# A decoder layer on one core: the first unit's maxima and values moved ahead of the attention loop

**Profile.** One profiled execution on the slowest core, in us unless ns is written; L12 is line 12 of the kernel. 1 busy time (PEld: TensorE's weight loads), 2 busy tenths in 40 slices (PEclk: granted clock), 3 DMA queues, 4 the chain that ended last, 5 costly groups with the idle time before them and its releaser, 6 DMA issues.

```text
span 1865.8 us, 27544 instructions
## 1 busy us (share of the span) xinstructions
PE 1753.6 (94%) x9204; PEld 853.6 (46%) x9204; DVE 1156.6 (62%) x2783; ACT 1151.5 (62%) x1554; POOL 891.5 (48%) x811
## 2 busy tenths in 40 slices
PE   5899999999999999999999999999999999999994
PEld 3444454454544445454543445445454444544453
DVE  5465647566475774746657575665656767375757
ACT  3566756666566765666656765666657676566653
POOL 2445445545544544556545454545545465544620
PEclk9899999999999999999999999999999999999997
DMA  5200000100200000010110000001020000000000
GB/s 166 46 13 1 1 12 1 24 12 13 57 1 12 1 18 7 1 35 1 46 24 1 12 1 24 1 1 35 1 57 1 2 1 24 12 1 1 1 12 12
DMA packets 96606, 32.32 MB, mean 17 GB/s; under 512 B 76304, under 2 KB 90704, under 8 KB 96464
## 3 DMA queue, kind: packets, MB, share of 16 engines
q1 hardware_dynamic: 96464, 30.56, 7.8%
HBM read 13.48 MB, written 4.19 MB: 9 GB/s over the span
## 4 chain that ended last, share of the span: by engine, by line
PE 75%; DVE 10%; ACT 7%; issue 5%; POOL 2%; DMA 0%; ACTq 0%; DVEq 0%; POOLq 0%; SPq 0%
PE attended L1290 21%; PE key_scores L1271 19%; PE misc L1200 7%; PE misc L1330 5%; PE max_scores L1249 5%; PE misc L1300 3%; PE misc L1370 2%; DVE relu L1934 2%; ACT relu L1648 2%; PE misc L1361 1%; PE misc L1434 1%; ACT probs L1657 1%; PE misc L1423 1%; PE misc L1205 1%; DVE row_stat L2225 1%
## 5 line engine op out<-in xcount | busy, mean ns | idle before, releaser
L1657 ACT ACTIVATE probs<-key_scores 128x1024 f32<-128x1024 f32 x512 | 524.2, 1024 | 481.0 <-PE key_scores L1271 401.8
L2429 POOL TENSOR_TENSOR prob_sum<-prob_sum,probs 128x512 f32<-128x512 f32 x383 | 491.7, 1284 | 151.3 <-ACT probs L1657 128.7
L1290 PE MATMUL attended<-probs,values 128*64 128x512 f32 x2048 | 557.7, 617 | 0.1
L1934 DVE CUSTOM_DVE_ANT_0 relu<-max_scores,relu 128x512 f32<-128x512 f32 x508 | 330.2, 687 | 330.3 <-PE max_scores L1249 329.2
L1271 PE MATMUL key_scores<-q_high,k_chain 64*128 64x512 f32 x2048 | 460.4, 446 | 13.0 <-ACT probs L1657 12.0
L1271 PEld LDWEIGHTS key_scores<-q_high,k_chain 64*128 64x128 f32 x2048 | 192.8, 185 | 453.2 <-issue 240.2
L1954 DVE TENSOR_TENSOR running_sum<-running_sum,probs 128x512 f32<-128x512 f32 x384 | 266.3, 693 | 11.1 <-ACT probs L1657 3.1
L1648 ACT ACTIVATE relu<-max_scores 128x1024 f32<-128x1024 f32 x254 | 259.0, 1020 | 21.5 <-PE max_scores L1249 15.8
L2425 POOL TENSOR_TENSOR prob_sum<-probs 128x512 f32<-128x512 f32 x64 | 82.1, 1283 | 359.0 <-PE misc L1300 352.3
L1249 PE MATMUL max_scores<-k_max,q_high 64*128 64x512 f32 x1016 | 210.2, 409 | 27.2 <-DVE row_max L1934 19.2
L1271 PE MATMUL key_scores<-q_low,k_chain 64*128 64x512 f32 x1024 | 204.3, 395 | 0.0
(11 more groups left out here) (435 smaller groups left out, 1929.0 us busy)
## 6 DMA issues: line engine op xcount, KB each, us to landing
k_chain<-k_chain SPq DMA_DIRECT2D x32, 256.0 KB, 3.7
shift_row<-row_max SPq DMA_DIRECT2D x512, 0.5 KB, 2.0
buf_a<-in_x SPq DMA_DIRECT2D x8, 512.0 KB, 4.0
k_max<-k_max SPq DMA_DIRECT2D x16, 256.0 KB, 3.4
x_in<-in_x SPq DMA_DIRECT2D x7, 512.0 KB, 4.2
out_x<-buf_b SPq DMA_DIRECT2D x7, 512.0 KB, 3.0
heads_out<-in_qkv_wT SPq DMA_DIRECT2D x1, 1536.0 KB, 10.0
wo<-in_o_wT SPq DMA_DIRECT2D x1, 1024.0 KB, 6.6
```

What stands on the lines that cost most here:

```text
L1290: tensor.matmul(attended[head * HD:(head + 1) * HD, :], values_of(b, g // 2)[:, kt, g % 2 * HD:(g % 2 + 1) * HD], prob_slot(u, kt, head), ...
L1657: scalar.activation(probs[(u * KT + kt) % len(probs)][:, :, :], key_scores[:, :, :], ACT.Exp).then_inc(S["exp"])
L1934: vector.tensor_tensor_reduce(out=relu_of(u, i)[:, head, :], in0=max_area(u, i)[:, head, :], in1=relu_of(u, i)[:, head, :], scale=1.0, sca ...
L2429: gpsimd.tensor_tensor(prob_sum[1][:, :], prob_sum[1][:, :], probabilities, ALU.add).then_inc(S["prob_sum1"])
```

**Starting point.**

| | us |
|---|---|
| median of 3 runs | 1867.39 |
| lowest, highest | 1863.63, 1867.97 |
| profiled execution, its own time | 1867.59 |
| profiled execution, span | 1865.8 |
| TensorE (PE) busy | 1753.6 (94%) |
| VectorE (DVE) busy | 1156.6 (62%) |
| ScalarE (ACT) busy | 1151.5 (62%) |
| GpSimd (POOL) busy | 891.5 (48%) |

**Task.**

```python
qkv = hidden_states @ qkv_w.T + qkv_b
xq, xk, xv = jnp.split(qkv, [H * D, H * D + KV * D], axis=-1)
scale = R_SOFTPLUS_0 / jnp.sqrt(jnp.float32(D)) * jax.nn.softplus(scaling)
xq = xq * scale[None, None, None, :]
scores = jnp.einsum('bhqd,bkhd->bhqk', xq, xk)
probs = jax.nn.softmax(scores.astype(jnp.float32), axis=-1).astype(xq.dtype)
out = jnp.einsum('bhqk,bkhd->bqhd', probs, xv)
```

**Patch.** The prologue now runs all eight maxima of unit 0, the four value projections of the first batch and the first two query projections before the loop begins; the loop begins at step 0 instead of step -14. Until the first attend, the misc banks are four (the attended bank and the running sum's are lent). The second unit's eight maxima run two to a step in steps 0 to 3, and the second part of the query weights is scaled and split in steps 0 and 1. For the first keys, k_max holds the first 512 keys and the second half less the first; ScalarE writes the one and VectorE the other from PSUM, and each is swapped by its own DMA. Some splits move between ScalarE and VectorE, and the softplus is cut into four stages.

```diff
@@ -89,6 +89,15 @@
     return u == 0 and i % 2 == 1
 
 
+def first_keys(b, half, c=None):
+    return (b, half) == (0, 0)
+
+
+def last_swap(b, half):
+
+    return (b, half, 1) if first_keys(b, half) else (b, half)
+
+
 def unit(u):
 
     t, p = divmod(u, PAIRS)
...
@@ -510,34 +517,71 @@
         plan.put("x_norm", 0, pair)
     for c in range(KC):
         plan.put_in_bank("x_T", 0, c)
+    plan.rings["misc"] = [5, 7, 2, 6]
     plan.put("x_stats", 1)
+    plan.put("softplus_a")
     plan.put("x_rstd", 1)
-    plan.put("softplus_a")
+    plan.put("softplus_b")
     for c in range(KC):
         plan.put("x_split", 0, c)
     for pair in range(NT // 2):
         plan.put("x_norm", 1, pair)
-    plan.put("split_k")
-    plan.put("softplus_b")
     for c in range(KC):
         plan.put_in_bank("x_T", 1, c)
+    plan.put("split_k")
+    plan.put("softplus_c")
+    for c in range(KC):
         plan.put("x_split", 1, c)
+    plan.put("split_v")
+    plan.put_in_bank("k_proj", 0, 0, 0)
+    plan.put("k_split", 0, 0, 0)
+    plan.put("k_diff", 0, 0, 0)
+    plan.put("max_swap", 0, 0, 0)
+    plan.put("softplus_d")
+    plan.put_in_bank("k_proj", 0, 0, 1)
+    plan.put("first_d")
+    plan.put("k_split", 0, 0, 1)
+    plan.put("k_diff", 0, 0, 1)
+    plan.put("max_swap", 0, 0, 1)
     plan.put("scale_q", 0)
     plan.put("split_q", 0)
-    for c in range(PER_BATCH):
-        plan.put_in_bank("k_proj", 0, 0, c)
-        plan.put("k_split", 0, 0, c)
-        plan.put("k_diff", 0, 0, c)
-    plan.put("max_swap", 0, 0)
-    plan.put("split_v")
+    plan.put("k_high", 0, 0, 0)
+    plan.put("k_low", 0, 0, 0)
+    plan.put("k_swap", 0, 0, 0)
+    for pair in range(2):
+        plan.put_in_bank("v_proj", 0, 0, pair)
+        plan.put("v_split", 0, 0, pair)
     run(q_projection(plan, 0))
-    for stage in ("k_high", "k_low"):
-        for c in range(PER_BATCH):
-            plan.put(stage, 0, 0, c)
-    for c in range(PER_BATCH):
-        plan.put("k_swap", 0, 0, c)
+    plan.put("k_high", 0, 0, 1)
+    plan.put("k_low", 0, 0, 1)
+    plan.put("k_swap", 0, 0, 1)
+    first_maxima(plan, 0, 0)
+    plan.put_in_bank("v_proj", 0, 1, 0)
+    first_maxima(plan, 1, 0)
+    plan.put("v_split", 0, 1, 0)
+    first_maxima(plan, 0, 2)
+    run(q_projection(plan, 1))
+    first_maxima(plan, 1, 2)
+    plan.put_in_bank("v_proj", 0, 1, 1)
+    plan.put("v_split", 0, 1, 1)
     for name in ("wkv", "ctxT", "mask", "sig", "wq2", "wout2", "cw1", "cw2", *TABLE_PARTS, "wo"):
         plan.put("load", name)
+    plan.rings["misc"], plan.turn["misc"] = [2, 6], -1
+
+
+def put_max(plan, second, u, i):
+
+    stage, taken = (("max_d", "relu"), ("max_s", "row_max"))[second]
+    plan.put(stage, u, i)
+    plan.take("key" if in_key_banks(u, i) else "max", (stage, u, i), 0, (taken, (stage, u, i), 0))
+    if second:
+        plan.put("max_rows", u, i)
+
+
+def first_maxima(plan, second, i):
+
+    for tile in (i, i + 1):
+        put_max(plan, second, 0, tile)
 
 
 def work_at_steps():
@@ -548,11 +592,8 @@
         found.setdefault(step, []).append((lane, make, args))
 
     period = PAIRS * KT
-    for n in range(PER_BATCH * NT // 2):
-        at_step(2 * n - 10, "preps", v_projection, 0, *divmod(n, 2))
     for c in range(PER_BATCH):
-        at_step(2 + c, "preps", k_projection, 0, 1, c)
-    at_step(-7, "background", later_weights)
+        at_step(c, "preps", k_projection, 0, 1, c)
     at_step(KT, "background", setup)
     for b in range(B - 1):
         start = b * PER_BATCH * period
...
@@ -594,12 +635,22 @@
             preps.go_on(0, EARLY)
         if not prepared:
             background.go_on(0, EARLY)
+        if step < NT:
+
+            put_max(plan, 0, 1, step)
         u, kt = unit_at(-PV_BEHIND)
         if u is not None:
             plan.put("attend", u, kt)
+            if step == PV_BEHIND:
+
+                plan.take_bank(5, ("attend", u, kt), None)
+                plan.take_bank(7, ("begin", u), None)
             if kt == KT - 1:
                 plan.put("raw_out", u)
             plan.put("add" if kt else "begin", *((u, kt) if kt else (u,)))
+        if step < 2:
+
+            plan.put(("scale_q", "split_q")[step], 1)
         units.go_on_all(LATE)
 
         room = (step + MAX_AHEAD) % 2 == 0
@@ -610,14 +661,10 @@
             plan.put("scores", u, kt)
             plan.take("key", ("scores", u, kt), 0, ("exp", ("scores", u, kt), 0))
         u, i = unit_at(MAX_AHEAD)
-        if u is not None:
-
-            second, tile = (i // 2 % 2, i // 4 * 2 + i % 2) if u == 0 else (i % 2, i // 2)
-            stage, taken = (("max_d", "relu"), ("max_s", "row_max"))[second]
-            plan.put(stage, u, tile)
-            plan.take("key" if in_key_banks(u, tile) else "max", (stage, u, tile), 0, (taken, (stage, u, tile), 0))
-            if second:
-                plan.put("max_rows", u, tile)
+        if step < NT:
+            put_max(plan, 1, 1, step)
+        elif u is not None and u > 1:
+            put_max(plan, i % 2, u, i // 2)
         for lane in (units, preps, background):
             lane.tidy()
     for lane in (preps, background):
...
 
-            def max_swap(b, half):
+            def max_swap(b, half, part=None):
+                if part == 0:
+                    sp.wait_ge(S["k_full"], before("k_full", "k_split", b, half, 0) + 1)
+                    swap(k_max, half, slice(512, SEQ), signal=f"max_swap{half}")
+                    return
+                if part == 1:
+                    sp.wait_ge(*after("first_d", "first_d"))
+                    swap(k_max, half, slice(0, 512), signal=f"max_swap{half}")
+                    return
                 sp.wait_ge(S["k_diff"], before("k_diff", "k_diff", b, half, 1) + 1)
                 sp.wait_ge(*after("k_full", "k_split", b, half, 1))
                 sp.wait_ge(*after("key_scores", "scores", last_unit(b, half), KT - 1))
...
@@ -1285,7 +1340,9 @@
                 for head in range(2):
                     pe.wait_ge(*after("exp", "scores", u, kt))
                     pe.wait_ge(*after("v_all", "v_split", b, PER_BATCH - 1, 1))
-                    if kt == 0:
+                    if u == 0 and kt == 0:
+                        pe.wait_ge(*freed("attend", u, kt))
+                    elif kt == 0:
                         pe.wait_ge(*after("raw_out", "raw_out", u - 1))
                     tensor.matmul(attended[head * HD:(head + 1) * HD, :], values_of(b, g // 2)[:, kt, g % 2 * HD:(g % 2 + 1) * HD],
                                   prob_slot(u, kt, head), start=kt == 0,
...
             def x_split(t, c):
+                if t == 0:
+                    return
                 act.wait_ge(*after("x_T", "x_T", t, c))
                 act.wait_ge(*after("q_proj", "q_proj", (t - 2) * PAIRS - 1))
                 scalar.activation(xT[t % 3][:, 0, c, :], bank("x_T", t, c)[:, :], ACT.Copy).then_inc(S["xT_high"])
 
...
-                act.wait_ge(S["softplus"], before("softplus", "softplus_b") + 1)
+            def softplus_c():
+                act.wait_ge(*after("softplus", "softplus_b"))
                 scalar.activation(soft(5), soft(4), ACT.Ln).then_inc(S["softplus_ln"])
+
+            def copy_weights(dst, at):
+                act.wait_ge(*loaded("qkv_w"))
+                scalar.activation(dst[:, 0], staged[:, :, at:at + dst.shape[3]], ACT.Copy).then_inc(S["copied"])
+
+            def split_k():
+                copy_weights(wk_hl, H * HD)
+
+            def split_v():
+                copy_weights(wv_hl, (H + KV) * HD)
...
-                if c == 0:
+                if first_keys(b, half):
+
+                    if c == 0:
+                        scalar.activation(k_max[:, 0, half, 512:SEQ], ps[:, :], ACT.Identity, bias=bias).then_inc(S["k_full"])
+                    else:
+                        act.wait_ge(*after("first_d", "first_d"))
+                    scalar.activation(k_full(b, half, c), ps[:, :], ACT.Identity, bias=bias).then_inc(S["k_full"])
+                    if c == 0:
+                        scalar.activation(k_diff(c)[:, 0:P], ps[:, 0:P], ACT.Identity, bias=bias).then_inc(S["k_full"])
+                elif c == 0:
...
                 dve.wait_ge(*after("x_T", "x_T", t, c))
-                dve.wait_ge(*after("xT_high", "x_split", t, c))
+                if t == 0:
+                    vector.tensor_copy(xT[t % 3][:, 0, c, :], bank("x_T", t, c)[:, :]).then_inc(S["first_high"])
+                    dve.wait_ge(*after("first_high", "x_split", t, c))
+                else:
+                    dve.wait_ge(*after("xT_high", "x_split", t, c))
                 dve.wait_ge(*after("q_proj", "q_proj", (t - 2) * PAIRS - 1))
                 vector.tensor_tensor(xT[t % 3][:, 1, c, :], bank("x_T", t, c)[:, :],
                                      xT[t % 3][:, 0, c, :].bitcast(F32), ALU.subtract).then_inc(S["xT_low"])
...
+                dve.wait_ge(*after("weights_high", "split_q", part))
+                less_high(wq_hl[:, :, :, columns], columns.start)
```

(105 more changed lines are left out.)

3 lines of the change are left out of this document (1 added, 2 removed).

**Estimate beforehand.** The prediction took the loop as bound by TensorE and the head, the first 60 us or so, as not bound by TensorE's own work. 14 us won less 4 gave about 10, hence 1857 us, between 1850 and 1864.

**Effect.** Change in run time: -0.48%.

| | before | after |
|---|---|---|
| median, us | 1866.93 | 1857.19 |
| lowest, highest, us | 1863.63, 1867.97 | 1856.28, 1858.87 |
| profiled execution, its own time and span, us | 1867.59, 1865.8 | 1856.28, 1854.5 |

The ratio is 0.9952, with a 95% interval of 0.9935 to 0.9969. Both kernels have four runs here. The profiled execution of the changed kernel is the fastest of its four.

A forecast was written before the change was run, and what follows sets the result against it.

The forecast's parts named there:

- 14 us, counted by the first key score: Head: the first key score starts near 38 us instead of 51.96, 14 us earlier.
- The first maximum, forecast at 27 us: Head: with the first swap freed of GpSimd's subtraction, the first maximum comes at 27 instead of 30.37 us.
- The eight maxima, forecast at 8.5 us: Head: unit 0's maxima alternate between two bank pairs; ScalarE and VectorE passes with one handover take about 8.5 us.
- The row: Head, before the first key score: the row of maxima takes about 2 us to arrive.
- The crowded steps: First loop steps: all eight maxima of the second unit, two a step, plus VectorE's weight split, cost 4 us.
- The clock: Head: the low clock should fall on the first steps again, so the prediction gave it nothing.
- The strongest way to the other side: Four crowded steps stall TensorE 4 us each at low clock, giving back all 14 us, near 1869 us; slower 0.05.

**Why the prediction was right.**

The forecast was 1857 us by a gain of about 10, and 1857.19 was measured, 9.74 us under the median before (5.8 to 12.1 by the interval of the ratio). Its mechanism held: the loop starts earlier, and the first steps, which take over some of the work, give a part of that back. That sum and median agree to 0.3 us is partly luck: single terms were off by up to 3 us, and they made up for one another. The exponentials below are ScalarE's, of the key scores, eight for each unit; their starts, and the leads (by how much earlier such a start comes), are read from one profiled execution of each kernel. The parts of the change are the order of the prologue and loop, the first keys (how the first key pairs are made and copied to the other partitions) and the banks (four PSUM banks instead of two for the prologue's projections).

- **Main cause.** The loop starts earlier: its first exponential moves from 53.93 to 39.66 us, by 14.27 us. The forecast had 14 us, counted by the first key score. That one moves by 15.50 us (51.96 to 36.46), but it does not need the row of maxima; the first matmul that does moves by 14.15 (53.24 to 39.09). Of the 14.27 us, 5.54 lie ahead of the first maximum (30.37 to 24.83) and 8.73 between it and the first exponential (23.56 to 14.83 us). In that second stretch eight maxima of unit 0 and one of unit 1 now stand ahead of the first key score instead of eight and three, and the VectorE work on the second part of the query weights (1.75, 0.95 and 1.76 us) no longer stands ahead of unit 0's last row maximum. How the 8.73 us divide between these two was not measured. With the first keys and the banks put back as before, so that the new order is left, the stretch took 18.40 us, and 15.79 when TensorE's wait ahead of it was filled with matmuls whose result nothing reads (idle matmuls); the kernel before with its wait filled took 21.23.
- **Which part of the change brings it.** Counted at the first exponential of unit 1, where the whole lead over the kernel before is 11.82 us, the new order alone, with first keys and banks put back, leads by 4.22 us. With the first keys alone put back the changed kernel loses 3.78 us there, with the four banks alone put back to two 3.54. The three together are 11.54: no part carries it alone. The share of the keys may be smaller: 1.95 of the 3.78 us stand at the first maximum, and most of the rest is a fall of the clock that also came in a kernel whose keys were not put back. The times cannot tell the parts from one another: the ratios with the keys or the banks put back (0.9951, 0.9949) are the changed kernel's (0.9952), and the order alone took 1861.39 us, 6.39 under the kernel before. The prediction had no term for the banks, and that was its gap. With two banks the first key projection starts at 16.72 instead of 14.77 us, since it waits for VectorE.
- **The first maximum, forecast at 27 us, came at 24.83.** The gain of 3.4 us was mis-sized, it was 5.54: with the first keys put back the maximum came at 26.78, and with two banks at 28.04.
- **The eight maxima, forecast at 8.5 us, took 11.6** (24.83 to 36.40, the end of the last row maximum). The sum had only the passes of ScalarE and VectorE and one handover; TensorE waited for two handovers (1.25 and 0.73 us), and value evictions and a query split stand between the passes on VectorE. The row came 2.7 us later, forecast at 2. These two misses, 3.8 us together, outweigh the 2.2 us of the first maximum; most of the rest is hidden because the forecast took the first key score of the kernel before for the one that needs the row (51.96 for 53.24).
- **The crowded steps, forecast to cost 4 us, cost 2.45.** These are the first steps of the loop, which now take two maxima of unit 1 each and the weight work. From the first exponential to the first of unit 1 it took 25.26 us before and 27.71 after, at a granted clock of 0.88 in both. With idle matmuls in the wait ahead of the first maximum of the kernel before, and in two waits of the changed kernel's first steps, the same stretch took 23.22 and 25.57 us, 2.35 apart at 0.98 and 1.00. The 4 us were mis-sized; that the clock would take about the same from both here, and could be given nothing in the sum, was right for these steps.
- **The clock as a rival for the whole gain.** It was shown to be a part only. The kernel before with its 5.74 us wait filled by 20 idle matmuls ran from 30 to 43 us at 1.00, gained 2.64 us at the first exponential and took 1864.82 us, 3.0 less; the change gains 14.27 us there. From 43 to 51.5 us that kernel still ran at 0.64, with TensorE busy for 4.08 us; at full clock these would be 2.6 us, so I estimate the clock's whole part at the first exponential at about 4 us. The forecast gave it nothing, and for the prologue that was a term left out: the changed kernel's clock stays at 1.00 up to 39 us in its profile.
- **The strongest way to the other side**, stalls of 4 us in each crowded step, did not come: TensorE's longest wait in the first eight steps was 1.8 us.
- **What the forecast did not see** are the falls of the clock later on, which moved the lead from 11.82 to 8.75 us and then up to 12.51. They come at stalls that both kernels have. The first, of 3.31 us against 2.60 before, is longer in the changed kernel, and the fall there came in every kernel with the new first keys or the four banks and in no other, so it may be a cost of the change and not chance. The span ends 11.3 us shorter in the profiled executions, and the medians are 9.74 apart.

The Trainium skill, "TensorE: Matmul & The Clock Gate", Part 1 ("The HAM clock gate"), says that the clock has two levels and that idleness brings the lower one. The traces agree on the levels: the clock was at 0.50 behind the wait of 3.31 us in the changed kernel and at 1.00 behind the one of 2.60 us at the same place before. They add that the fall can come or stay away at the same place: the query projection behind waits of 1.25 and 0.73 us took 1.65 us in the changed kernel, and 2.93 behind 1.26 and 0.73 in the same kernel with idle matmuls put into later waits. This changes no term above.

Open: how much of a lead at the head reaches the end. In the profiles the 3.78 us lost with the first keys put back are 3.71 at the last exponential, and the 3.54 lost with two banks are 4.45, but the medians of these kernels are only 2.3 and 2.4 us over the changed kernel's. The order alone with its wait filled led the same kernel unfilled by 2.77 us at unit 1 and by 0.80 at the last exponential, and both took 1861.39 us.

**What to carry to other kernels.**

The head of a software pipeline is a chain of waits even where its steady state is bound by one engine: count what stands between the first input and the first step, move what that step doesn't need behind it, and lend the buffers that the steady state reserves. Price the pieces by the start of the same instruction in two timelines: here a shift of 3.5 us was plain in the trace and within the interval of the times. But look at the clock in both before you believe a shift: at one place of the head it alone made 1.3 us between two executions. A wait of TensorE can cost twice, once as idle time and once by the half clock behind it: idle matmuls in a wait of 2.76 us left the first maximum where it was and brought the first exponential 2.62 us forward. So a wait taken away at the head can be worth more than its length.

**What the runs showed of the hardware.**

I had not expected matmuls of no use to pay: 4.69 us of them, put into a wait of the kernel before, brought the first exponential of unit 1 forward by 4.68 us in the profiled execution, because what followed ran at 1.00 instead of 0.78 (30.3 to 43 us) and at 0.98 instead of 0.88 (the first eight steps). Nor had I expected that the clock may fall or not fall at the same stall. Behind like waits of about 2 us in all, the same six matmuls took 1.65 us and 2.93 us in two executions.
